# Four tables for 32 samples in each gather, chunks written to the items in runs of four, the bottom row as the last item

**Trace summary.** How to read it: one execution, slowest core, us unless ns; L and a number is a source line. 1 busy time by engine, 2 the same in 40 slices (tenths; PEclk the granted TensorE clock), 3 DMA queues, 4 the chain that set the end, 5 groups by cost and what they waited for, 6 DMA issues and landing times.

```text
span 691.1 us, 13421 instructions
## 1 busy us (share of the span) xinstructions
PE 640.2 (93%) x5200; PEld 609.4 (88%) x5200; DVE 500.1 (72%) x1009; ACT 400.9 (58%) x664; POOL 444.3 (64%) x423
## 2 busy tenths in 40 slices
PE   2879779979999999999999999999999999999997
PEld 1558669979899989999999989999999989998987
DVE  4995676665868678686959687776968686867563
ACT  3665555555657566564747465655757475755343
POOL 6777777777777767777677767786777757200000
PEclk9989989999999999999999999999999999999999
DMA  4553443656445634575346644664456634531251
GB/s 124 133 157 53 84 90 69 141 148 162 108 84 147 190 73 110 138 174 139 94 87 185 147 109 74 168 167 104 110 113 187 149 97 82 143 123 37 92 166 44
DMA packets 28977, 82.97 MB, mean 120 GB/s; under 512 B 8659, under 2 KB 8915, under 8 KB 28915
## 3 DMA queue, kind: packets, MB, share of 16 engines
q1 hardware_dynamic: 15604, 54.84, 25.8%
q0 software_dynamic: 13312, 27.29, 23.1%
HBM read 82.08 MB, written 0.01 MB: 119 GB/s over the span
## 4 chain that ended last, share of the span: by engine, by line
PE 70%; DVE 9%; POOL 8%; ACT 5%; DMA 5%; issue 3%; ACTq 0%
PE mp L647 17%; PE mp L649 15%; PE mp L648 15%; POOL G L371 8%; PE gp L752 7%; PE gp L751 7%; PE tp L734 5%; PE tp L762 3%; DMA raw<-wstream 2%; DVE E L540 2%; ACT E L504 2%; DMA G<-tables,idx_all 2%; DVE Wring L537 2%; ACT staged L456 2%; DVE B L537 1%
## 5 line engine op out<-in xcount | busy, mean ns | idle before, releaser
L371 POOL DMA_INDIRECT G<-tables,idx_all x416 | 443.1, 1065 | 147.5 <-issue 122.5
L456 ACT ACTIVATE staged<-mp,biases 128x256 f32<-128x256 f32 (+1 forms) x200 | 99.2, 499 | 153.0 <-PE mp L649 145.7
L647 PE MATMUL mp<-A,Wring 128*128 128x256 f32 (+1 forms) x544 | 166.4, 306 | 11.2 <-ACT staged L456 6.7
L649 PE MATMUL mp<-A,Wring 128*128 128x256 f32 (+1 forms) x544 | 158.5, 291 | 0.0
L648 PE MATMUL mp<-A,Wring 128*128 128x256 f32 (+1 forms) x544 | 158.3, 291 | 0.0
L537 DVE TENSOR_TENSOR Wring<-raw,Wring 128x1024 fp32r<-128x1024 f32 (+2 forms) x99 | 119.0, 1209 | 40.2 <-ACT Wring L474 33.7
L540 DVE SCALAR_TENSOR_TENSOR E<-E,tp 128x512 fp32r<-128x512 f32 (+1 forms) x112 | 128.5, 1149 | 24.6 <-ACT E L504 23.3
L504 ACT ACTIVATE E<-tp 128x512 fp32r<-128x512 f32 (+1 forms) x112 | 120.2, 1076 | 24.4 <-PE tp L734 24.4
L647 PEld LDWEIGHTS mp<-A,Wring 128*128 128x128 f32 x544 | 104.6, 192 | 16.5 <-ACT staged L456 11.4
L752 PE MATMUL gp<-E 128*123 128x112 f32 x512 | 113.5, 271 | 0.0
L751 PE MATMUL gp<-E 128*123 128x112 f32 x512 | 110.4, 265 | 0.0
(11 more groups left out here) (55 smaller groups left out, 1013.1 us busy)
## 6 DMA issues: line engine op xcount, KB each, us to landing
raw<-wstream SPq DMA_DIRECT2D x96, 512.0 KB, 3.6
G<-tables,idx_all POOLq DMA_INDIRECT x416, 3.5
raw<-wt SPq DMA_DIRECT2D x5, 512.0 KB, 4.0
raw<-xt SPq DMA_DIRECT2D x2, 384.0 KB, 3.1
raw<-bw SPq DMA_DIRECT2D x1, 512.0 KB, 5.0
idx_all<-idx SPq DMA_DIRECT2D x1, 208.0 KB, 2.7
raw<-bw SPq DMA_DIRECT2D x1, 192.0 KB, 2.8
raw<-bw SPq DMA_DIRECT2D x1, 128.0 KB
```

The costliest lines, as they stand in the source:

```text
L371: pool.indirect_dma_start(G[:, t * D:(t + 1) * D], None, tables, bass.IndirectOffsetOnAxis(idx_all[:, U * TABLES + t:U * TABLES + t + 1], ...
L456: act.activation(staged[:, (ns - 1) % 2, 0:w], mp[:, mp_bank(st), 0:w], ACT.Relu, bias=biases[:, col:col + 1]).then_inc(block_emptied, 1)
L647: pe.matmul(o, whi, xhi, start=(k == 0), stop=False)
L649: last = pe.matmul(o, wlo, xhi, start=False, stop=(k == last_k))
```

**Old kernel.**

| what | value |
|---|---|
| time, median of 3 runs | 693.47 us |
| the profiled execution's own time, its span | 692.88 us, 691.1 us |
| TensorE busy | 640.2 us, 93% |
| VectorE busy | 500.1 us, 72% |
| ScalarE busy | 400.9 us, 58% |
| GpSimd busy | 444.3 us, 64% |
| gathers `G` on GpSimd | 416 of 1,065 ns, 443.1 us; idle before them 147.5 us, of it issue 122.5 us |
| a gather, from issue to landing (median) | 3.5 us |
| `E` from `tp` on ScalarE, L504 | 112 of mean 1,076 ns (median 1,132 ns), 120.2 us |
| `E` from `tp` on VectorE, L540 | 112 of mean 1,149 ns (median 1,228 ns), 128.5 us |
| `staged` from `mp` on ScalarE, 128x512 | 0.69 to 0.70 us |
| head: indices landed, index arithmetic ended | 3.46 us, 5.50 us |
| head: table offsets (iota) on GpSimd | 0.85 us, lasts 0.52 us |

**Reference program.**

```python
x = numerical_input                                   # 2048 x 13
for w, b in bot_params:                               # 512, 256, 128
    x = relu(x @ w.T + b)
bottom = x
emb = vmap(lambda tbl, idx: tbl[idx])(emb_tables, categorical_inputs.T)   # 26 tables, 12500 x 128
concat = concatenate([bottom[:, None, :], transpose(emb, (1, 0, 2))], axis=1)   # 2048 x 27 x 128
inter = einsum('bnd,bmd->bnm', concat, concat)
ti, tj = tril_indices(27, -1)
y = concatenate([bottom, inter[:, ti, tj], pad], axis=1)   # 128 + 351 + 1
for w, b in top_params[:-1]:                          # 1024, 1024, 512, 256
    y = relu(y @ w.T + b)
return y @ w.T + b                                    # 1
```

**Change tried.** A DMA of a chunk takes the rows of four tables for 32 samples, in the order sample by sample, where it took one table for 128 samples. The transposed chunk then has the four items of a sample beside each other, and is written to `E` in runs of four. So that the runs begin at a multiple of four, the table items take places 0 to 25 and the bottom row place 26; the host orders the first top weight's columns to match. The indices are laid out for this on the host, and the table numbers of the indices are worked out on the core from two more iotas and three more VectorE instructions. The last chunk has two tables, and each of its two DMAs takes 64 samples.

```diff
--- before.py
+++ after.py
@@ -62,6 +62,8 @@
 CHUNK = 4
 CHUNKS = -(-TABLES // CHUNK)
 WIDTH = [min(CHUNK, TABLES - CHUNK * k) for k in range(CHUNKS)]
+FULL = CHUNK * (TABLES // CHUNK)
+BOTTOM = TABLES
 GROUPS = 8
 GRAMS = P // (S * GROUPS)
 FWDS = -(-ITEMS // CHUNK)
@@ -353,9 +355,14 @@
         @block.gpsimd
         def _(pool):
 
-            offs = X[:].rearrange("p a b -> p (a b)").bitcast(I32)[:, 0:UNITS * TABLES]
-            pool.iota(offs.rearrange("p (a t) -> p a t", t=TABLES), pattern=[[0, UNITS], [VOCAB, TABLES]],
+            offs, lanes = (X[:].rearrange("p a b -> p (a b)").bitcast(I32)[:, c:c + UNITS * TABLES] for c in (0, 1536))
+            offs = offs.rearrange("p (a t) -> p a t", t=TABLES)
+            pool.iota(lanes, pattern=[[0, UNITS * TABLES]], base=0, channel_multiplier=1).then_inc(table_offsets, 1)
+            pool.iota(offs[:, :, 0:FULL].rearrange("p a (k c) -> p a k c", c=CHUNK),
+                      pattern=[[0, UNITS], [CHUNK, FULL // CHUNK], [0, CHUNK]],
                       base=0, channel_multiplier=0).then_inc(table_offsets, 1)
+            pool.iota(offs[:, :, FULL:TABLES], pattern=[[0, UNITS], [0, TABLES - FULL]],
+                      base=FULL, channel_multiplier=0).then_inc(table_offsets, 1)
             pool.memset(ident[:], 0.0).then_inc(consts, 1)
             pool.wait_ge(consts, 1)
             pool.affine_select(out=ident[:], in_=ident[:], compare_op=ALU.not_equal, fill=1.0, base=0,
@@ -390,7 +397,7 @@
 
         def item0_views(U):
 
-            return (*(E[:, h, :, 0].rearrange("d (g s) -> d g s", s=S) for h in range(2)), item0_source(U))
+            return (*(E[:, h, :, BOTTOM].rearrange("d (g s) -> d g s", s=S) for h in range(2)), item0_source(U))
 
         def gram_views(s, U, h):
 
@@ -404,9 +411,9 @@
 
         def chunk_views(U, k):
 
-            hi, lo = (E[:, h, :, 1 + CHUNK * k:1 + CHUNK * k + WIDTH[k]].rearrange("d p i -> d i p") for h in range(2))
+            hi, lo = (E[:, h, :, CHUNK * k:CHUNK * k + WIDTH[k]] for h in range(2))
             src = tp[:, tp_bank(("chunk", U, k)), 0:WIDTH[k] * P]
-            return hi, lo, src.rearrange("d (i p) -> d i p", i=WIDTH[k])
+            return hi, lo, src.rearrange("d (p i) -> d p i", i=WIDTH[k])
 
         def out_tiles(b):
 
@@ -615,17 +622,24 @@
 
             n_idx = UNITS * TABLES
             scratch = X[:].rearrange("p a b -> p (a b)")
-            offs = scratch[:, 0:n_idx].bitcast(I32)
+            offs, lanes = (scratch[:, c:c + n_idx].bitcast(I32) for c in (0, 1536))
             wrap, clamped = scratch[:, 512:512 + n_idx], scratch[:, 1024:1024 + n_idx]
+            by_unit = lanes.rearrange("p (a t) -> p a t", t=TABLES)
+            dve.wait_ge(table_offsets, 3)
+            dve.tensor_scalar(by_unit[:, :, 0:FULL], by_unit[:, :, 0:FULL], CHUNK - 1, None, ALU.bitwise_and
+                              ).then_inc(idx_step, 1)
+            dve.tensor_scalar(by_unit[:, :, FULL:TABLES], by_unit[:, :, FULL:TABLES], TABLES - FULL - 1, None,
+                              ALU.bitwise_and).then_inc(idx_step, 1)
+            dve.wait_ge(idx_step, 2)
+            dve.tensor_tensor(offs, lanes, offs, ALU.add).then_inc(idx_step, 1)
             dve.wait_ge(idx_landed, 16)
             dve.tensor_scalar(wrap, idx_all[:], 0.0, float(VOCAB), ALU.is_lt, ALU.mult).then_inc(idx_step, 1)
-            dve.wait_ge(idx_step, 1)
+            dve.wait_ge(idx_step, 4)
             dve.tensor_tensor(clamped, wrap, idx_all[:], ALU.add).then_inc(idx_step, 1)
-            dve.wait_ge(idx_step, 2)
+            dve.wait_ge(idx_step, 5)
             dve.tensor_scalar(clamped, clamped, 0.0, float(VOCAB - 1), ALU.max, ALU.min).then_inc(idx_step, 1)
-            dve.wait_ge(idx_step, 3)
-            dve.wait_ge(table_offsets, 1)
-            dve.tensor_tensor(idx_all[:], clamped, offs, ALU.add).then_inc(idx_ready, 1)
+            dve.wait_ge(idx_step, 6)
+            dve.scalar_tensor_tensor(idx_all[:], offs, float(VOCAB), clamped, ALU.mult, ALU.add).then_inc(idx_ready, 1)
             dve.wait_ge(small_landed, 48)
             run(dve, step)
 
@@ -786,8 +800,14 @@
 
     v = {k.replace("L0_rec_", ""): np.asarray(a) for k, a in inputs.items()}
 
-    idx = [v["r_categorical_inputs"][b:b + w].reshape(S, n, P // S, TABLES).transpose(2, 0, 1, 3).reshape(P, -1)
+    def by_chunk(rows):
+
+        parts = [rows[:, CHUNK * k:CHUNK * k + w].reshape(w, P) for k, w in enumerate(WIDTH)]
+        return np.concatenate(parts).T
+
+    idx = [v["r_categorical_inputs"][b:b + w].reshape(S, n, P // S, TABLES).transpose(1, 2, 0, 3).reshape(n, P, TABLES)
            for b, w, n in zip(BASE, WIDE, SEG_UNITS)]
+    idx = [by_chunk(rows) for seg in idx for rows in seg]
     xt3 = np.zeros((96, BATCH), np.float32)
     bw03 = np.zeros((96, BOT_SIZES[0]), np.float32)
     for q in range(3):
@@ -806,7 +826,9 @@
 
 
 
-    order = [D + m * (m - 1) // 2 + n for n in reversed(range(COLS)) for m in range(n + 1, ITEMS)]
+    place = [*range(1, ITEMS), 0]
+    pairs = [sorted((place[n], place[m])) for n in reversed(range(COLS)) for m in range(n + 1, ITEMS)]
+    order = [D + j * (j - 1) // 2 + i for i, j in pairs]
     cols = list(range(D)) + order + [TOP_IN - 1]
     w0 = np.zeros((1024, 4 * P), np.float32)
     w0[:, :TOP_IN] = v["tw0"][:, cols]
```

**Estimate beforehand.** The prediction took TensorE to bound the kernel. From 693.5 us it took 7 us of returned waits and added 0.3 us of index arithmetic, giving 686.5 us as its forecast, with 679 to 693.5 us as the range.

**Outcome.** Run time went down by 2.3%.

The changed kernel takes 679.12 us (median of 4 runs, 677.76 to 680.76), where the kernel before took 694.47 us beside it (693.21 to 697.8). The ratio is 0.9774, with a 95% interval of 0.9751 to 0.9797: 2.3% faster. The profiled execution's span is 676.0 us, where it was 691.1 us.

What follows compares the result with a forecast made beforehand.

Steps and rivals of the forecast that it cites:

- What bounds the kernel: Whole kernel: TensorE bounds it, busy for 640.2 of 691.1 us, and the change gives it the same matmuls.
- The evictions: Chunks written into the items: about 0.45 us less for each of 96, some 45 us of VectorE and 40 of ScalarE.
- What TensorE gets back: TensorE's waits for evictions and splits after 60 us: half of 14 us comes back, 7 us.
- The head: Start of the kernel: 2 us may come back with VectorE nearly full, but the gathers take it again.
- The index arithmetic: Before the gathers: three more VectorE instructions of about 1.2 us, mostly before the indices land at 3.46 us; costs 0.3 us.
- The slower case: GpSimd's gathers: 0.1 us more on each of 416 gives about 705 us; slower by over 1% had chance 0.07.
- The opposite risk: GpSimd's gathers: rows from four tables make each costlier, and the kernel ends slower, at about 705 us.

**Why the prediction was right about the cause and too small in the sum.**

The main cause of the measured gain is the order in which a chunk is written to the items. Written in runs of four where it had been written 128 bytes apart, with the gathers, the indices and the place of the bottom row as before, the kernel took 680.67 us beside 694.32 us. With all of the change but that order, it took 693.44 us beside 695.6 us.

- **What bounds the kernel, right.** The prediction said that TensorE bounds it and that its matmuls stay the same. It went on with 5,200 matmuls, and 3,885 of them fit into the 450 us that had held 3,764.
- **The evictions, right, and under-sized.** It put their length down to the 128-byte stride and forecast 0.45 us less for each of 96 chunks, some 45 us on VectorE and 40 us on ScalarE. A 512-element eviction fell from 1,228 to 681 ns and from 1,146 to 596 ns, and the 96 of them by 52.4 us on VectorE and 52.6 us on ScalarE. Both went below the contiguous writes that had been the yardstick, which took 714 ns on VectorE and a mean of 680 ns on ScalarE (the prediction put 700). That the stride of the write alone matters is shown on ScalarE; VectorE, with the same places, also reads ScalarE's half back from the items, and no run parts its read there from its write.
- **What TensorE gets back, the step that failed.** The prediction took TensorE's recorded waits for evictions and splits after 60 us, 14.2 us, and gave half of them back, 7 us. The half had no row behind it: those waits fell to 2.6 us, so four fifths came back, 11.6 us. And the sum of recorded idle time was too small a measure. Between 150 and 600 us it fell by 8.7 us, while the same matmuls took 14.0 us less. There 17 waits, entered as 8.9 us of idle time, had held up the matmuls by 11.9 us; they are all gone. A wait is part hidden behind the recorded end of the matmul before it: one wait entered as 0.54 us of idle time had cost 0.78 us. These two made a 7 us term of a gain of 15 us.
- **Both engines, not stated.** The prediction named the two savings without saying which of them TensorE feels. With the runs on ScalarE alone the kernel took 686.3 us, on VectorE alone 686.12 us, with neither 693.44 us. Both act on the same 17 waits, for weight splits and block evictions that stand behind a chunk: their late starts came to 11.5 us with both engines slow, and to 4.6 and 5.1 us with one of them fast.
- **The head, right.** The prediction gave nothing for the first 150 us, as GpSimd issues the gathers at its own pace. They held 744 matmuls after and 736 before, which is about 1 us, and the waits for gathers after 60 us went from 6.5 to 8.5 us.
- **The index arithmetic, right.** It forecast 0.3 us. The first gather starts at 6.07 us, where it started at 5.79 us.
- **Two sums.** 693.5 - 7 + 0.3 is 686.8, not 686.5. The slower case, 42 us against 25 us of slack, adds up to about 710 us, not 705.
- **The opposite risk did not come.** It was that gathers from four tables cost more. On GpSimd a gather took 1,050 ns, where it took 1,065 ns, and it landed in 2.7 us, where it took 3.5 us.

The Trainium skill bears on the evictions. Its page "Vector Engine (DVE) Microarchitecture Reference", section 5.2, Measured stream behaviour on trn2, says that a VectorE stream keeps its full rate only in runs of at least two neighbouring 4-byte words that start on an 8-byte boundary, and gives 1.054 ns a column for such runs and 1.30 ns for pairs on an odd word (it measured that one on the sources). By the difference of the 512- and the 256-element eviction, the trace agrees for aligned runs, (681 - 412) / 256 = 1.05 ns an element; single words 128 bytes apart took (1,228 - 676) / 256 = 2.16 ns. For the odd word it agrees only in part: written in runs of four from the second place, 512 elements took 734 ns in place of 681, but 256 elements in pairs that began at place 25 took 416 ns, beside 415 ns for pairs from place 24. So the odd start alone cost nothing here; a run of four from the second place also passes a multiple of four places, and no run parts the two.

What stays open is the small rest. The gathers, the bottom row's place and the index arithmetic together made 0.3% when added without the runs, and no run parts them. With the runs and the old gathers, the aligned places gave 680.68 us beside 695.6 us (0.9792, 0.9768 to 0.9817), which can't be told from the 0.9799 (0.9778 to 0.9821) without them.

**What to carry to other kernels.**

Before anything is rearranged upstream, try the order of the loop inside the instruction: the same elements, read with a large step from PSUM and written in runs of four, made a 512-element eviction take 0.6 to 0.75 us in place of 1.15 to 1.23 us, and two changed lines gave 2.0 of the 2.3% of the whole change. When the bounding engine is above 90% busy, count what it gets through in a stretch (matmuls started in 450 us) and compare that with an undisturbed stretch; recorded idle time showed 8.7 of 14.0 us. And where two other engines work one after the other on what holds it up, expect both savings to count: here each engine alone gave about half.

**What the runs showed of the hardware.**

- **Gathers that read one row many times landed later.** The look-up takes an index beyond a table's end as the last row; in 21 of the 26 tables the indices are drawn up to about 100,000 for 12,500 rows, so about seven in eight of these tables' indices fetch that row. Gathers of one table landed in 3.5 us and took 23.1% of the DMA engines' time; gathers of four tables, with up to four such rows, 2.7 us and 14.8% (2.8 to 3.0 us and 13.8 to 14.1% in three other runs with these gathers); rows spread over 8,192, 2.5 us and 13.1%, with the same bytes and packets. That it is the repeated row, and not the set of rows in some other way, is the plain reading of the three and was not parted further. It moved the time by nothing that could be measured in the run that spread the rows (0.9988, 0.9966 to 1.001).
- **The step of the read in PSUM cost nothing here, that of the places in SBUF nearly half of the eviction.** ScalarE only writes these places; VectorE reads one half there and writes the other. Read at 512 bytes apart and written in runs of four, VectorE took 681 ns and ScalarE 596 ns; read without a gap, the same. Read at 16 bytes apart and written 128 bytes apart, 1,224 and 1,122 ns.
- **ScalarE minds the start of a run of four more than VectorE.** With runs of four that begin at the second place ScalarE took 745 ns in place of 596 ns, and VectorE 734 in place of 681 ns. With pairs that begin at place 25 in place of 24 neither took longer: 398 and 416 ns, where it was 401 and 415 ns.
